# A four-block decoder on one core: the second expert layer by sorted rows, the first norm in one pass, another order of heads in two attention layers

## What was changed

It has three parts that run and one of bookkeeping.

**L1f sorted.** It joins `SORTED`. After the softmax, DVE finds the top two, copies their weights to `give` and makes the plan with `assign_slots`. ACT scales each row of the kept norm by its first weight and POOL by its second, into `given_rows`; SP writes these 4096 rows to memory in two DMAs of 1 MB. Then `carry_rows` and 40 tiles as in the other sorted layers: one product with w1 and w3 side by side (256 columns), DVE adds the row b1, b3 of the tile's expert, ACT applies the Silu, one transpose, one product with w2 and its bias row, DVE multiplies with the w3 half. The shared expert's products stand in the same loop, three pieces to every five tiles. Because the rows carry their weight already, `add_back` is two plain adds. The row vectors `wide` grow by 1024 columns.

**First norm.** x is loaded in two halves. DVE computes the moments of all 16 tiles, POOL one power, DVE centres all 16 tiles into a buffer of its own.

**Order of heads.** In L0a and L2x TensorE turns head one first. At even steps: head one turned, `weigh`, scores, head zero turned, fills. At odd ones: head one turned, `back`, head zero turned, fills, scores. L2a keeps its order.

**Bookkeeping.** `KEPT` names the layers whose unscaled rows go to memory, and the tail of L1x writes into `kept_xn`.

```diff
+    "L1f": dict(chunks=[1] * 8, glu=True, ahead=1),
...
+for _n, _w in [("gamma", 128), ("beta", 128), ("L0f_gb", 8), ("L2f_bias", 16), ("L1f_b13", 2048)]:
...
-_place("L1f", "wB", [("w1", 1024, 128), ("w2", 1024, 128), ("w3", 1024, 128),
+_place("L1f", "wB", [("w13", 2048, 128), ("w2", 1024, 128),
...
-SORTED = ["L0f", "L3f"]
+SORTED = ["L0f", "L1f", "L3f"]
+KEPT = ["L0f", "L3f"]
...
+        first_xn = oT[:, :].rearrange("p (n d) -> p n d", d=D)
...
+        shared_mid = prob_flat[:, 0:1024].rearrange("p (i n) -> p i n", i=4)
+        joint = qz[:, 1024:2048].rearrange("p (i n) -> p i n", i=4)
+        kept_xn = hT[:, :, :, :].rearrange("p a c n -> p (a c n)").rearrange("p (n d) -> p n d", d=D)
+        given_rows = W["wA"][:, 8192:12288].rearrange("p (k n d) -> p k n d", k=2, d=D)
...
+            if layer == "L1f":
+                return psT[1][:, 0:128]
...
-            sp.dma_start(x[:, :, :], x_view).then_inc(s_load["x"], 16)
+            for i, half in enumerate(("x", "x2")):
+                sp.dma_start(x[:, 8 * i:8 * i + 8, :], x_view[:, 8 * i:8 * i + 8, :]).then_inc(s_load[half], 16)
...
+                if l == "L3x":
+                    given_view = d["kept_L1f"].rearrange("(k n p) d -> p k n d", k=2, p=P)
+                    for k in range(2):
+                        sp.wait_ge(s_given, 32)
+                        sp.dma_start(given_view[:, k, :, :], given_rows[:, k, :, :]).then_inc(s_given_kept, 16)
+                    bring_back("L1f")
...
-            for b in range(B):
-                inverse_root()
+            pool.wait_ge(s_var, 1)
+            g.tensor_tensor(first_rstd[:, :], first_ve[:, :], mhalf[:, 0:1].broadcast_to([P, NT]), ALU.pow).then_inc(s_rstd, 1)
+            powers[0] = 1
...
+                        if layer == "L1f":
+                            pool.wait_ge(s_shares, 1)
+                            for n in range(NT):
+                                g.tensor_scalar(given_rows[:, 1, n, :], kept_xn[:, n, :], give[:, 1, n:n + 1], 1.0,
+                                                ALU.mult, ALU.mult).then_inc(s_given, 1)
...
+                if layer == "L1f":
+                    act.wait_ge(s_shares, 1)
+                    for n in range(NT):
+                        a_.activation(given_rows[:, 0, n, :], kept_xn[:, n, :], ACT.Copy, scale=give[:, 0, n:n + 1]).then_inc(s_given, 1)
...
+                    if 0 <= z < SLOTS and layer == "L1f":
+                        act.wait_ge(s_joined, z + 1)
+                        if z >= 2:
+                            act.wait_ge(s_tile_turn, base + z - 1)
+                        a_.activation(mid[:, z % 2, 0:128], joint[:, z % 4, 0:128], ACT.Silu).then_inc(s_tile_mid, 1)
+                        if z % 5 in (1, 3):
+                            b, c = z // 5, z % 5 // 2
+                            act.wait_ge(s_shg, 2 * b + c + 1)
+                            if b:
+                                act.wait_ge(s_shh, 2 * (b - 1) + c + 1)
+                            a_.activation(sg[:, c, :], psS[1][:, 0:256], ACT.Silu).then_inc(s_shs, 1)
+                    if 1 <= z <= SLOTS and layer == "L1f":
+                        act.wait_ge(s_tile_turn, base + z)
+                        if z >= 3:
+                            act.wait_ge(s_tile_down, base + z - 2)
+                        copy(midT[:, (z - 1) % 2, 0:128], psO[(z - 1) % 2][:, 0:128]).then_inc(s_tile_midT, 1)
...
-                def turn(m):
+                def turn(m, heads):
                     n, H = m // 2, 2 * q0 + m
-                    for i in range(2):
+                    for i in heads:
...
                 for m in range(-5, NH + 12):
                     z = m - LAG
-                    if z % 2 == 0 and 0 <= z // 2 - 1 < NH // 2:
-                        weigh(z // 2 - 1)
+                    if layer == "L2a":
+                        if z % 2 == 0 and 0 <= z // 2 - 1 < NH // 2:
+                            weigh(z // 2 - 1)
+                        if 0 <= z < NH:
+                            turn_blocks(z)
+                        if z % 2 and 0 <= (z - 3) // 2 < NH // 2:
+                            back((z - 3) // 2)
+                        if 0 <= m + 2 < NH:
+                            scores(m + 2)
+                        fills(layer, m)
+                        continue
                     if 0 <= z < NH:
-                        (turn_blocks if layer == "L2a" else turn)(z)
-                    if z % 2 and 0 <= (z - 3) // 2 < NH // 2:
-                        back((z - 3) // 2)
-                    if 0 <= m + 2 < NH:
-                        scores(m + 2)
-                    fills(layer, m)
+                        turn(z, (1,))
+                    if z % 2:
+                        if 0 <= (z - 3) // 2 < NH // 2:
+                            back((z - 3) // 2)
+                        if 0 <= z < NH:
+                            turn(z, (0,))
+                        fills(layer, m)
+                        if 0 <= m + 2 < NH:
+                            scores(m + 2)
+                    else:
+                        if 0 <= z // 2 - 1 < NH // 2:
+                            weigh(z // 2 - 1)
+                        if 0 <= m + 2 < NH:
+                            scores(m + 2)
+                        if 0 <= z < NH:
+                            turn(z, (0,))
+                        fills(layer, m)
...
+                def shared_up(b, c):
+                    toks = xT(layer)[:, S * b:S * b + S]
+                    if c:
+                        pe.wait_ge(s_shh, 2 * b + 1)
+                    elif b:
+                        pe.wait_ge(s_sho, b)
+                    for i, name in enumerate(("sg", "su")):
+                        ins = mm(psS[1][:, 256 * i:256 * i + 256], w(layer, name)[:, P * c:P * c + P], toks, start=True, stop=True)
+                    ins.then_inc(s_shg, 1)
+                def shared_down(b):
+                    pe.wait_ge(s_shh, 2 * b + 2)
+                    for t in range(T):
+                        for c in range(2):
+                            ins = mm(psS[1][:, P * t:P * t + P], shared_mid[:, 2 * (b % 2) + c, P * t:P * t + P],
+                                     w(layer, "sd")[:, P * c:P * c + P], start=c == 0, stop=c == 1)
+                    ins.then_inc(s_shd, 1)
...
+                    if layer == "L1f":
+                        mm(set_of(z)[0][:, 0:256], gotT[:, z % 2, :], expert_cols("w13", z, 0, 256), start=True, stop=True).then_inc(s_tile_up, 1)
+                        return
...
-                    for c in range(4):
+                    for c in range(1 if layer == "L1f" else 4):
...
+                    if layer == "L1f" and z:
+                        pe.wait_ge(s_tile_y, base + z)
...
+                    if layer == "L1f":
+                        mm(o, midT[:, z % 2, 0:P], expert_cols("w2", z, 0, P), start=True, stop=False)
+                        mm(o, onesb[:, :], bias_parts[:, bass.ds(part_of[z] * P + ROWS["L1f_b2"], P)], start=False,
+                           stop=True).then_inc(s_tile_down, 1)
+                        return
...
+                    if layer == "L1f" and z < SLOTS:
+                        if z % 5 in (0, 2):
+                            shared_up(z // 5, z % 5 // 2)
+                        if z % 5 == 4:
+                            shared_down(z // 5)
...
+            def given_experts():
+                layer, base = "L1f", z0("L1f")
+                word = [dve.value_load(words[0:1, k:k + 1]) for k in range(5)]
+                for z in range(SLOTS + 3):
+                    if z < SLOTS:
+                        dve.wait_ge(s_tile_up, base + z + 1)
+                        if z >= 4:
+                            dve.wait_ge(s_tile_y, base + z - 3)
+                        part = (word[z // 8] >> (3 * (z % 8))) & 7
+                        tt(joint[:, z % 4, :], set_of(z)[0][:, 0:256],
+                           wide[:, bass.ds(part * 256 + WIDE["L1f_b13"][0], 256)], ALU.add).then_inc(s_joined, 1)
+                    if 2 <= z < SLOTS + 2:
+                        y = z - 2
+                        dve.wait_ge(s_tile_down, base + y + 1)
+                        if base + y >= 4:
+                            dve.wait_ge(s_sent[y % 4], 16 * ((base + y) // 4))
+                        tt(y_sb[:, y % 4, :], y_bank(layer, y), joint[:, y % 4, 128:256], ALU.mult).then_inc(s_tile_y, 1)
+                    if z < SLOTS and z % 5 in (1, 3):
+                        b, c = z // 5, z % 5 // 2
+                        dve.wait_ge(s_shs, 2 * b + c + 1)
+                        if b >= 2:
+                            dve.wait_ge(s_shd, b - 1)
+                        tt(shared_mid[:, 2 * (b % 2) + c, :], sg[:, c, :], psS[1][:, 256:512], ALU.mult).then_inc(s_shh, 1)
+                    if z and z % 5 == 0:
+                        b = z // 5 - 1
+                        dve.wait_ge(s_shd, b + 1)
```

(50 more changed lines are left out.)

206 lines of the change are left out of this document (27 added, 179 removed).

## The program it belongs to

```python
def _L1_ffn_ref(x, gate_w, w1, b1, w2, b2, w3, b3, sw1, sw2, sw3):
    scores = jax.nn.softmax(xt @ gate_w.T, axis=-1)
    top_vals, idx = jax.lax.top_k(scores, 2)
    xs = xt[:, None, :] * weights[:, :, None]     # weights: the scores at idx
    for e in range(8):
        mask = (idx == e)
        h = silu(einsum('tkd,hd->tkh', xs, w1[e]) + b1[e])
        x2 = einsum('tkh,dh->tkd', h, w2[e]) + b2[e]
        x3 = einsum('tkd,hd->tkh', xs, w3[e]) + b3[e]
        y = y + sum(x2 * x3 * mask[:, :, None], axis=1)
    z = silu(xt @ sw1.T) * (xt @ sw2.T) @ sw3.T
    return y + z
```

## Baseline

| | |
|---|---|
| median of 3 runs | 2480.33 us (2479.04 to 2481.06) |
| the profiled execution, its own time | 2470.18 us |
| its span, first to last instruction | 2468.4 us |
| mean granted clock of TensorE, share of full speed | 0.936 |
| busy: TensorE | 2121.4 us, 86% of the span |
| busy: DVE | 1490.2 us, 60% |
| busy: ACT | 1191.5 us, 48% |
| busy: POOL | 840.0 us, 34% |
| memory read and written | 36.72 and 8.42 MB |

### Profiler output for the unedited kernel

The page is one execution under the profiler, slowest core; times in us unless marked ns, Lnnn a source line. Parts: engine busy times, 40 slices in busy tenths (PEclk is TensorE's granted clock), DMA queues, the critical chain, the costliest instruction groups (busy, mean ns, idle before and its releaser), DMA issues. The chain is left out here.

```text
span 2468.4 us, 49089 instructions
## 1 busy us (share of the span) xinstructions
PE 2121.4 (86%) x16557; PEld 1610.6 (65%) x16557; DVE 1490.2 (60%) x4049; ACT 1191.5 (48%) x3518; POOL 840.0 (34%) x1531
## 2 busy tenths in 40 slices
PE   5999799997698799799898999789976999982596
PEld 4666577776476466788675666578865677762364
DVE  3777466564435566677465677588865656555423
ACT  2777465553224565122575688522234656550132
POOL 2234555433471243223211566300001433330254
PEclk9999899999799899899899899899999999995798
DMA  6000000001111001000100000000000020000012
GB/s 188 1 2 2 1 4 6 3 6 71 32 50 40 1 1 59 1 1 1 32 3 2 1 1 2 1 1 1 1 1 1 3 106 6 4 5 3 18 41 80
DMA packets 28310, 48.25 MB, mean 20 GB/s; under 512 B 4785, under 2 KB 21633, under 8 KB 26817
## 3 DMA queue, kind: packets, MB, share of 16 engines
q1 hardware_dynamic: 22948, 34.63, 4.2%
q0 software_dynamic: 5120, 10.50, 1.4%
HBM read 36.72 MB, written 8.42 MB: 18 GB/s over the span
## 5 line engine op out<-in xcount | busy, mean ns | idle before, releaser
L803 POOL TENSOR_SCALAR prob<-prob,share 128x256 f32<-128x256 f32 x640 | 294.2, 478 | 442.7 <-DVE share L2328 442.7
L1035 ACT ACTIVATE prob<-psS,peak 128x256 f32<-128x256 f32 x640 | 294.2, 472 | 226.3 <-DVE peak L2309 226.3
L2309 DVE TENSOR_REDUCE peak<-psS 128x2 f32<-128x512 f32 x320 | 206.2, 686 | 183.0 <-PE psS L1444 182.8
L1287 PE MATMUL psT<-ident,prob 128*128 128x128 f32 x2048 | 290.2, 283 | 0.3 <-ACT probT L932 0.3
L1287 PEld LDWEIGHTS psT<-ident,prob 128*128 128x128 f32 x2048 | 226.2, 143 | 90.2 <-issue 78.8
L697 POOL TENSOR_TENSOR rstd<-ve,mhalf 128x2 f32<-128x2 f32 x104 | 72.9, 701 | 566.3 <-DVE ve L1935 566.2
L932 ACT ACTIVATE probT<-psT 128x512 f32<-128x512 f32 x240 | 145.2, 605 | 9.8 <-PE psT L1287 7.1
L1444 PE MATMUL psS<-qz 64*128 64x256 f32 x896 | 127.1, 402 | 5.8 <-ACT prob L1035 5.8
L1035 ACT ACTIVATION_READ_ACCUMULATOR prob<-psS,peak 128x1 f32 x640 | 129.7, 203 | 0.0
L2328 DVE RECIPROCAL share<-total 128x2 f32<-128x2 f32 x320 | 52.2, 163 | 116.7 <-ACT prob L1035 116.7
L2335 DVE COPY probT<-psT 128x512 f32<-128x512 f32 x160 | 110.0, 688 | 2.2 <-PE psT L1287 1.7
(11 more groups left out here) (562 smaller groups left out, 5431.0 us busy)
## 6 DMA issues: line engine op xcount, KB each, us to landing
wA<-in_L0f_up SPq DMA_DIRECT2D x1, 2048.0 KB, 17.4
wA<-in_L0f_down SPq DMA_DIRECT2D x1, 2048.0 KB, 22.3
wA<-in_L0f_b SPq DMA_DIRECT2D x1, 2048.0 KB, 7.3
wA<-in_L3f_gate SPq DMA_DIRECT2D x1, 2048.0 KB, 8.0
wA<-in_L3f_up SPq DMA_DIRECT2D x1, 2048.0 KB, 12.9
wA<-in_L3f_down SPq DMA_DIRECT2D x1, 2048.0 KB, 17.3
wB<-in_L1f_w SPq DMA_DIRECT2D x3, 512.0 KB, 8.8
wA<-in_L2f_gate SPq DMA_DIRECT2D x1, 1152.0 KB, 5.4
```

The source lines that it names most:

```text
L803: ins = g_.tensor_scalar(z, z, share[:, 2 * (g % 2) + i, t:t + 1], 1.0, ALU.mult, ALU.mult)
L1035: ins = a_.activation(prob[:, 2 * (g % 2) + i, 256 * t:256 * t + 256], psS[i][:, 256 * t:256 * t + 256], ACT.Exp, bias=peak[:, i, t:t + 1] ...
L1287: return nc.tensor.transpose(out_, in_, ident[:, :])
L2309: v.tensor_reduce(peak[:, i, :], psS[i][:, :].rearrange("p (t k) -> p t k", t=T), AX.X, ALU.max, negate=True).then_inc(s_pair_max, 1)
```

## Forecast, written ahead of the run

L1f was taken as bound by TensorE computing all eight experts for every row. L1f −27.5, first norm −7.5, heads −8 and −3 sum to −46: 2480.3 becomes 2434 us, range 2418 to 2460 for 8 in 10.

## Timing with the edit

New time over old: 0.9849, so faster.

| | before | after |
|---|---|---|
| median of 4 runs | 2480.69 us (2479.04 to 2485.23) | 2445.82 us (2439.41 to 2447.26) |
| ratio, 95% interval | | 0.9849 (0.983 to 0.9868) |
| profiled execution, its own time | 2470.18 us | 2446.65 us |
| its span | 2468.4 us | 2444.9 us |
| mean granted clock of TensorE | 0.936 | 0.918 |

The kernel is 34.9 us (1.4%) faster by the medians; forecast were 46 and 2434 us. The measured 2445.8 lies inside the range given, 2418 to 2460, and 3 us above the likeliest case's own 2426 to 2443. The two profiled executions differ by 23.5 us only.

A forecast was written before the change was run, and what follows sets the result against it.

The forecast's parts named there:

- the likeliest case: Whole kernel: all parts gain as summed, 2434 us, own range 2426 to 2443; chance 47%.
- L1f, −27.5 forecast: L1f: sorted, its span ends at 1153.8 in place of 1181.4, 27.5 us less; bounds −31 to −17.
- the tile phase: L1f's 40 tiles at POOL's 2.56 us each, 102.4, plus 3 us fill and drain: 105.7, between 102.4 and 111.8.
- the rival of the slow chain: L1f's tile loop: one tile's chain or a lower TensorE clock sets the pace, 3.1 us a tile, 2456 us; chance 11%.
- POOL's scalings beside the plan: L1f's plan: POOL's 16 scalings could stall DVE by up to 4.8 us, 2439 us; chance 9 of the likeliest 47%.
- First norm, −7.5 forecast: Kernel start: L0a's first product can begin at 21.3 in place of 28.8 us, −7.5 (−4.5 to −8.3).
- Heads, −8 and −3 forecast: New head order: L0a −8 us (0 to −9.9), L2x net −3 (+6 to −9), from shorter waits for `normalize`.
- the growth of the fills' wait: L2x: fills lose a 1.13 us block of scores ahead of them and keep 0.55 of transposes, 8 x 0.55 = +4.4 us.
- Work of TensorE is neither added nor removed: L0a and L2x: the new head order was taken to leave TensorE's amount of work unchanged, only waits shrinking.
- the rival that the order gives nothing: L0a and L2x: `weigh` waits for ACT instead of DVE, so the heads' −11 us is missing, 2448 us; chance 24%.
- the whole is slower: Attention layers: ACT becomes the pace, TensorE loses 1.13 us in each of 64 quads, +72 us, 2517 us; chance 9%.
- a better end, 2422: Tile phase at 102.4, both `normalize` waits gone and first norm at 8.3: −58 us, 2422 us; chance 9%.

The follow-up runs named there:

- e6: The changed kernel with L1f's 40 fetches issued by SP as plain copies of 128 rows in place of POOL's indirect ones, leaving out the gather; 2417.65 us in one run.
- before, again: The unchanged kernel before, run once more for a second profile; 2483.03 us in one run.
- e7: The changed kernel with, in L0a and L2x, both heads turned in one run of eight transposes, then the weighing product; 2441.86 us, ratio 0.9855 to before.
- e9: The changed kernel with L0a in the new order and L2x turning both heads in one run, then the weighing product; 2437.15 us, ratio 0.9824 to before.
- e11: The changed kernel with L2x turning both heads in one run before weighing, plus eight idle products in L2a's first two waits; 2427.60 us, ratio 0.979 to before.

## Looking back

### Why the prediction was nearly right, and where it was short

**L1f, −27.5 forecast, −20.3 measured alone (−21.4 in the profile).** The mechanism was right: plan as in L0f (first fetch 25.1 us behind the first routing instruction, 24.6 forecast), scaled rows hidden by it, the loop at POOL's pace (2.57), which e6 shows to be POOL's. The term that was mis-sized is the tile phase, 109.9 for 105.7: I gave fill and drain 3 us, and they and the middle took 7.5. (102.4 and 3 are 105.4, so the 105.7 was a slip of 0.3; without it the forecast was −28.0.) The waits were 3.45 before the first send (3.75 less the gap), 2.0 in the last six tiles, where no fetch separates the sends and the chain shows, and some 2.0 in the middle, about 1055 and 1077. At both places TensorE had waited for a fetched tile just before, 1.82 and 0.65 us (the first of them landed 3.7 us behind its issue, where the median is 2.5), and the clock was 0.50 from 1052 to 1055 and again at 1073 to 1075. So there the rival of the slow chain was true for two tiles, by way of the clock. The rest of the shortfall: the sums and tails took 22.2 us where I had 20.9, and the first sum came 4.5 behind the last send where I had 4.05.

**POOL's scalings beside the plan.** The port rule of the Trainium skill ("SBUF — State Buffer", "SBUF: two separate sides") gave an estimate of up to 4.8 us for this. The trace agrees in kind and is far below that estimate: while they ran, DVE's product of 128x128 (L2038), 0.29 us in L0f's plan, took 0.37, one of 128x8 (L2034) 0.34 for 0.17, and POOL's scalings 0.35 for 0.30. The stretch of the plan beside them took 6.04 us (991.52 to 997.56) where L0f's took 5.34 (618.32 to 623.66), 0.7 longer, and the rest of the plan the same 11.1.

**First norm, −7.5 forecast, −10.1 in the profile, −6.5 by the medians (interval −1.7 to −11.4).** The profile's figure lies outside my −4.5 to −8.3, which was too narrow by its own terms: the lower sum of 19.1 makes −9.7. The power, 2.94 for 2.4, was a little dear. The other terms were put too high: the halves landed earlier (DVE's statistics ran from 4.98 without a gap and ended at 8.3, not 9.8), the aggregates took 1.17 for 2.0 and the centrings 4.27 for 4.8; and the context did not bind, by 0.3 us. So the median's nearness to the forecast is luck. What it lacks against 10.1 is within its interval and not settled: in that kernel's profile L0a was 243.0 and L2x 246.9 where before, again, had 240.4 and 243.5, at clocks of 0.93 and 0.90 for 0.94 and 0.91; the changed kernel, which has the same norm, has 0.95 and 0.91 there.

**Heads, −8 and −3 forecast; −10.0 by the medians (interval −8.2 to −15.6).** In the profiles L0a is some 6 us shorter with the order alone and 4 in the changed kernel. L2x, compared at the same clock, is 1.0 shorter (0.93: 241.5 before, 240.5 with the order alone) and 0.3 (0.91: 243.5 before, again, and 243.2 after); so the near hit of the median isn't borne out layer by layer. The waits for `normalize` vanished as forecast, and the growth of the fills' wait, +4.4 forecast, was +4.3. Both layers kept less than these waits give. Over four batches of L0a, 109.7 to 206.0 before and 100.2 to 194.7 after, the transposes of the probabilities (line, form, count, busy us, mean ns, idle before them) were these, before and then after:

```profile
L1287 PE MATMUL psT<-ident,qz 128*128 128x128 f32 x131 | 17.7, 278 | 0.0
L1287 PE MATMUL psT<-ident,prob 128*128 128x128 f32 x128 | 17.3, 278 | 0.0
```

```profile
L1296 PE MATMUL psT<-ident,qz 128*128 128x128 f32 x128 | 20.4, 282 | 0.0
L1296 PE MATMUL psT<-ident,prob 128*128 128x128 f32 x128 | 19.6, 281 | 0.5
```

They keep TensorE 40.0 us busy in place of 35.0. In these four batches a wait for `normalize` of 4.4 us went, TensorE's idle time fell from 4.7 to 0.6 and its busy time rose from 91.6 to 93.9 (less than the transposes alone, since records of different products overlap): 94.5 us in place of 96.3, 1.8 less. So the step that failed is "Work of TensorE is neither added nor removed": transposes in blocks of four cost more than in blocks of eight. In L2x they took 81.1 for 71.5 us at the same clock (order alone, before). e7, in blocks of eight again, has 36.4 over the four batches, so most of the 5.0 is the break; a batch took 24.1 us before, 23.6 after and 23.9 in e7, which met other waits.

**L2a, at nothing forecast,** stays at nothing by the second profile of before, with the open question on its frequency above.

**The rivals.** The measured time alone, 2445.8, fits the rival that the order gives nothing (2448) better than the sum (2434). It is the order's own kernel, 8.2 to 15.6 us faster than before, that refutes it. Where the 11 us are missing depends on the measure: by the medians of the single kernels 7 of them are L1f's; in the profile of the changed kernel against that of before, again, L1f is 5 short (−22.1), the heads are 7 short (−4.4 for −11), and the start, 2.6 better than forecast, hides a part of it. That the whole is slower is refuted by the result; the loop paced by a tile's chain or by a low clock was true of two tiles in the middle and of the last six; a better end, 2422, came only with e9's order in L2x and idle products that the change does not have.

### What to carry to other kernels

Before differences of two profiles are explained layer by layer, profile the old kernel twice: here one layer's 8 us were the clock's, and looked like a price of the change. In a loop that two indirect transfers per tile pace, count each wait at both ends and in the middle too; the pace itself was easy. An order that closes one wait is judged by the waits behind it, layer by layer: the best order of the two layers was not the same.

### What the runs showed of the hardware

TensorE's clock was 0.50 behind L1f and stayed there through 25 us of L2a in which TensorE was busy without a break (1156 to 1181, above); eight idle products in L2a's first waits, 0.44 us each at the high clock, were worth 10.8 us of L2a (176.4 in e9, 165.6 in e11) and 9.6 us of the medians, which come from two series (2437.15 less 2427.60). One fp32 product of 128 rows and 256 columns is recorded as two, one every 0.22 us. Behind the first of a layer, an indirect transfer took POOL 0.94 to 1.0 us to issue, with a gap of 0.30 behind it, in L0f and L1f alike; a loop with two of them per tile ran at 2.57 us a tile. POOL's power took 0.72 us on 128x2 and 2.94 on 128x16.
